# Half of g and all of y rounded to bf16 on GpSimd and turned by DMA, in a quantised feed-forward kernel

## The diff under test

From tile 2 to tile 27 ("halved"), TensorE transposes only the first 512 columns of the rounded g; GpSimd makes the other 512 bf16 integers (g_q), and a DMA transpose writes them straight into g_t. The rounded y is bf16 as well, made on GpSimd (y_q) from the f32 that ScalarE writes, and a DMA transpose writes it straight into y_t, so that VectorE's cast falls away from pair 3 on. ScalarE issues the loads of x from quad 4 on and the stores of quads 0 to 4, each a whole quad. The matrices of the first eight tiles are gathered directly, and the others are loaded three quads ahead, in two halves placed between the DMA transposes. On VectorE, h_scale and o_scale are one multiplication for a pair, each scale's ring is longer, and the steps for y stand together ahead of a pair's tiles. On TensorE the product for y stands ahead of the product with w2 in a step. The diff, cut to its core:

```diff
-    DIRECT = 6
+    DIRECT = 8
     RING = 4
     TURNED = 3
+    HALVED = 2, 28
+    GROUPS = 4
+    SPLIT = 4 * P
...
+        y_q = sb("y_q", [P, 2, 2 * D], BF16)
...
+        g_q = sb("g_q", [P, RING, H - SPLIT], BF16)
...
+        def halved(s):
+            return not isinstance(s, int) or HALVED[0] <= s < HALVED[1]
...
+            def load_mix(quad, samples):
+                sp.wait_ge(y_ready, 2 * quad - 2)
+                for j in samples:
+                    rows = mix_dram.rearrange("(n j) c d -> j c n d", j=SPT)[j][:, QUAD * quad:QUAD * (quad + 1), :]
+                    diag = mix[quad % 2][C * j:C * j + C, :].rearrange("c (k p) -> c k p", k=QUAD)
+                    sp.dma_start(diag[:, :, C * j:C * j + C], rows).then_inc(mix_in[quad % 2], 16)
             def turn_pair(pair, n):
-                sp.wait_ge(y_int_ready, pair + 1 - TURNED)
-                sp.wait_ge(y_int_ready, pair + 1 - TURNED)
+                sp.wait_ge(y_q_ready, pair + 1 - TURNED)
+                sp.wait_ge(h_ready, 2 * pair - 2)
+                sp.wait_ge(h_ready, 2 * pair - 2)
                 sp.sem_inc(turn_issued, 1)
-                sp.dma_start_transpose(y_turned[:, n, :].rearrange("p (c q) -> p c q", q=P),
-                                       y_int[:, n, :]).then_inc(y_turned_in, 16)
...
+                sp.dma_start_transpose(y_t[:, n, :].rearrange("p (c q) -> p c q", q=P),
+                                       y_q[:, n, :]).then_inc(y_t_ready[n], 16)
+            def turn_half(s, k):
+                sp.wait_ge(g_q_ready, s + 1 - HALVED[0])
+                sp.wait_ge(g_q_ready, s + 1 - HALVED[0])
+                sp.sem_inc(turn_issued, 1)
+                sp.dma_start_transpose(g_t[:, k, SPLIT:H].rearrange("p (c q) -> p c q", q=P),
+                                       g_q[:, k, :]).then_inc(g_turned_in[k], 16)
...
+            load_mix(3, range(SPT))
             turn_pair(3, 1)
-            load_mix(3, 1)
...
+            turn_half(2, 2)
+            turn_half(3, 3)
+            for quad in range(1, QUADS - 1):
+                turn_pair(2 * quad + 2, 0)
+                if quad + 3 < QUADS:
+                    load_mix(quad + 3, range(SPT // 2))
+                turn_half(QUAD * quad, 0)
+                if quad + 3 < QUADS:
+                    load_mix(quad + 3, range(SPT // 2, SPT))
+                turn_half(QUAD * quad + 1, 1)
+                turn_pair(2 * quad + 3, 1)
+                turn_half(QUAD * quad + 2, 2)
+                turn_half(QUAD * quad + 3, 3)
+            store(QUAD * (QUADS - 3), QUAD)
+            for first, count in ((TILES - 8, 2), (TILES - 6, 2), (TILES - 4, 2), (TILES - 2, 1), (TILES - 1, 1)):
+                store(first, count)
+            sp.wait_ge(stored, 16 * (QUADS - 2 + 5))
...
+            gather(range(0, DIRECT - 2))
             pool.wait_ge(cond_col_ready, 1)
             nc.gpsimd.indirect_dma_start(
                 out=mix_samples[:, :], out_offset=None, in_=cond_w.rearrange("s c d -> s (c d)"),
                 in_offset=bass.IndirectOffsetOnAxis(ap=cond_col[:, :], axis=0)).then_inc(samples_in, 16)
+            gather(range(DIRECT - 2, DIRECT))
...
+            def whole_half(k):
+                nc.gpsimd.tensor_scalar(g_q[:, k, :], g_mag[:, k, SPLIT:H], -MAGIC, 1.0,
+                                        ALU.add, ALU.mult).then_inc(g_q_ready, 1)
+            def whole_pair(n):
+                nc.gpsimd.tensor_scalar(y_q[:, n, :], y_mag[:, n, :], -MAGIC, 1.0,
+                                        ALU.add, ALU.mult).then_inc(y_q_ready, 1)
...
+            with pool.Fori(0, QUADS // 2 - 1):
+                for odd in (1, 0):
+                    for k in range(QUAD):
+                        if k % 2 == 0:
+                            pool.wait_ge(y_mag_ready, mixed)
+                            pool.reg_add(mixed, mixed, 1)
+                            whole_pair(k // 2)
+                        pool.wait_ge(g_inv_ready, scaled)
+                        pool.reg_add(scaled, scaled, 1)
+                        round_tile(QUAD * odd + k, k)
+                        pool.wait_ge(g_mag_ready, rounded)
+                        pool.reg_add(rounded, rounded, 1)
+                        whole_half(k)
...
-                for c in range(HK):
+                for c in range(SPLIT // P if halved(s) else HK):
                     ins = nc.tensor.transpose(turned[:, c * P:(c + 1) * P],
                                               halves(g_mag[:, k, c * P:(c + 1) * P]), ident[:, :])
                 ins.then_inc(gt_ps_ready, 1)
...
+                if halved(s):
+                    pe.wait_ge(g_turned_in[k], 16 * quad + 16)
...
-            def step(i, k, stage1_n=None, parity=0):
-                s = QUAD * i + k
-                up(s, k, 2 * i + k // 2)
-                down(s - 4, k)
+            def step(quad, k, stage1_n=None, parity=0):
+                s = QUAD * quad + k
+                up(s, k, quad)
                 if stage1_n is not None:
-                    mix_pair(i + 1, parity, stage1_n)
+                    mix_pair(quad + 1, stage1_n, parity)
+                down(s - 4, k, quad - 1)
                 turn(s - 2, (k - 2) % RING)
...
-            def pair_step(pair, n):
+            def pair_step(pair, p4):
                 dve.wait_ge(y_max_done, pair + 1)
-                nc.vector.tensor_scalar(y_step[:, 2 * n:2 * n + 2], y_max[:, 2 * n:2 * n + 2], EPS, INV_QMAX,
-                                        ALU.max, ALU.mult).then_inc(y_step_done, 1)
-            def pair_inv(pair, n):
+                for e in range(2):
+                    ins = nc.vector.tensor_scalar(y_at(p4, unit, e, 1), y_at(p4, top, e, 1), EPS, INV_QMAX,
+                                                  ALU.max, ALU.mult)
+                ins.then_inc(y_step_done, 1)
+            def pair_inv(pair, p4):
                 dve.wait_ge(y_step_done, pair + 1)
-                nc.vector.reciprocal(y_inv[:, 2 * n:2 * n + 2], y_step[:, 2 * n:2 * n + 2]).then_inc(y_inv_ready, 1)
...
-            def copy_pair(pair, n):
...
-                else:
-                    dve.wait_ge(y_turned_in, 16 * (pair + 1 - TURNED))
-                    nc.vector.tensor_copy(y_t[:, n, :], y_turned[:, n, :]).then_inc(y_t_ready, 1)
-            def tile_max(s, k):
...
+            def copy_pair(pair):
+                dve.wait_ge(yt_ps_ready, pair + 1)
+                nc.vector.tensor_scalar(y_t[:, pair % 2, :], yt_ps[:, 0:2 * D], -HALF_OFFSET, None,
+                                        ALU.add).then_inc(y_t_ready[pair % 2], 16)
...
-            def tile_o_scale(s, k):
-                nc.vector.tensor_scalar(o_scale_of(s, k), g_max[:, k:k + 1], EPS, w2_unit[:, :],
-                                        ALU.max, ALU.mult).then_inc(o_scale_done, 1)
...
+            def out_scales(p4, e=0, count=4):
+                nc.vector.tensor_tensor(y_at(p4, out_scale, e, count), y_at(p4, unit, e, count),
+                                        w_means[:, e:e + count], ALU.mult).then_inc(scales_ready, 1)
+            def result(s, t8, scaled):
...
-            def stage1_step(i, k, pair, n):
-                s = QUAD * i + k
-                if not isinstance(s, int) or s >= 4:
-                    result(s - 4, k)
-                tile_max(s, k)
-                copy_pair(pair - 1, 1 - n)
-                pair_max(pair, n)
-                pair_step(pair, n)
-                tile_step(s, k)
-                pair_inv(pair, n)
-                tile_inv(s, k)
-                pair_h_scale(1 - n)
-                tile_o_scale(s, k)
+            def finished(quad, k, odd):
+                result(QUAD * (quad - 1) + k, QUAD * (1 - odd) + k, 2 * quad + 1 + k // 2)
+            def tile_scales(s, t8):
+                tile_max(s, t8)
+                tile_step(s, t8)
+                tile_inv(s, t8)
...
             with dve.Fori(0, QUADS // 2 - 1) as i:
-                for quad in (2 * i + 1, 2 * i + 2):
-                    for n in range(2):
-                        stage1_step(quad, 2 * n, 2 * quad + 2 + n, n)
-                        step(quad, 2 * n + 1)
-            copy_pair(2 * QUADS - 1, 1)
-            pair_h_scale(1)
+                for odd in (1, 0):
+                    quad = 2 * i + 2 - odd
+                    for k in range(QUAD):
+                        if k % 2 == 0:
+                            pair_scales(2 * quad + 2 + k // 2, 2 * (1 - odd) + k // 2)
+                        finished(quad, k, odd)
+                        tile_scales(QUAD * quad + k, QUAD * odd + k)
+                        if k % 2 == 1:
+                            out_scales(2 * (1 - odd) + k // 2)
...
-            def round_pair(pair, n):
...
-                if not isinstance(pair, int) or pair >= TURNED:
-                    for e in range(2):
-                        ins = nc.scalar.activation(y_int[:, n, e * D:(e + 1) * D], y_ps[:, e * D:(e + 1) * D],
```

(132 more changed lines are left out.)

212 lines of the change are left out of this document (82 added, 130 removed).

## What the kernel has to compute

```python
# x (128, 32, 256), conditions (128,), cond weights (200, 32, 32), w1 (1024, 256), w2 (256, 1024), all f32
def _act_quant(x):
    scale = 127.0 / jnp.clip(jnp.max(jnp.abs(x), axis=-1, keepdims=True), EPS)
    return jnp.clip(jnp.round(x * scale), -128.0, 127.0) / scale
def _weight_quant(w):
    scale = 1.0 / jnp.clip(jnp.mean(jnp.abs(w)), EPS)
    return jnp.clip(jnp.round(w * scale), -1.0, 1.0) / scale
def _bitlinear(x, w):   # in value: _act_quant(x) times _weight_quant(w) transposed
    ...
y = jnp.einsum('bct,bcd->bdt', x, weights[conditions])
g = gelu_tanh(_bitlinear(y, w1))
out = x + _bitlinear(g, w2)
```

## The kernel as it stood

| | before |
|---|---|
| median time | 108.71 us |
| profiled execution: time, span | 108.67 us, 106.9 us |
| TensorE matmul busy | 95.3 us (89%) |
| VectorE busy | 92.6 us (87%) |
| ScalarE busy | 83.4 us (78%) |
| GpSimd busy | 46.1 us (43%) |
| maximum of g, VectorE | x32, 1212 ns each |
| gelu, ScalarE | x32, 1125 ns each |
| rounding of g, GpSimd | x31, 1119 ns each |
| copy of the turned g, ScalarE | x29, 1028 ns each |
| maximum of y, VectorE | x16, 684 ns each |
| o_scale, VectorE | x32, 204 ns each |
| DMA transpose, issue to landing | 2.5 us median |

### Profiler output for the unedited kernel

The page is one execution under the profiler, slowest core; times in us unless marked ns, Lnnn a source line. Parts: engine busy times, 40 slices in busy tenths (PEclk is TensorE's granted clock), DMA queues, the critical chain, the costliest instruction groups (busy, mean ns, idle before and its releaser), DMA issues.

```text
span 106.9 us, 2653 instructions
## 1 busy us (share of the span) xinstructions
PE 95.3 (89%) x773; PEld 67.7 (63%) x773; DVE 92.6 (87%) x270; ACT 83.4 (78%) x112; POOL 46.1 (43%) x56
## 2 busy tenths in 40 slices
PE   4975685969799999999999999999999999798990
PEld 1433363646567777777777777776777776566770
DVE  5267879899699998998999999989999999599981
ACT  4026979398898988989797979797979797996710
POOL 6577706542525352625262525352535344435400
PEclk9999999999999999999999999999999999999999
DMA  0997465555713854275328343843314140403025
GB/s 11 305 300 242 161 232 172 156 140 112 227 24 76 269 61 118 52 192 174 101 51 272 88 104 77 234 128 76 94 53 108 39 122 25 135 12 107 0 98 196
DMA packets 21731, 13.75 MB, mean 129 GB/s; under 512 B 11668, under 2 KB 20980, under 8 KB 21724
## 3 DMA queue, kind: packets, MB, share of 16 engines
q1 hardware_dynamic: 21244, 13.05, 43.3%
q0 software_dynamic: 336, 0.62, 1.8%
q10 hardware_dynamic: 144, 0.00, 0.1%
HBM read 7.34 MB, written 4.62 MB: 112 GB/s over the span
## 4 chain that ended last, share of the span: by engine, by line
PE 49%; DMA 12%; DVE 9%; issue 8%; ACT 7%; POOL 7%; SPq 3%; POOLq 1%; ACTq 0%; DVEq 0%
PE h_ps L417 15%; PE gt_ps L442 8%; PE y_ps L406 8%; PE yt_ps L458 7%; PE o_ps L458 7%; POOL mix_rows L334 6%; DMA mix_samples<-in_cond_w,cond_col 5%; DMA mix<-mix_dram 3%; ACT g L798 3%; ACT g_t L807 3%; PE h_ps L458 3%; DVE g_max L593 2%; DMA y_turned<-y_int 2%; DMA mix_dram<-mix_samples 2%; PE h_ps L476 2%
## 5 line engine op out<-in xcount | busy, mean ns | idle before, releaser
L356 POOL TENSOR_SCALAR g_mag<-g,g_inv 128x1024 f32<-128x1024 f32 x31 | 34.7, 1119 | 46.5 <-DVE g_inv L611 46.5
L593 DVE TENSOR_REDUCE g_max<-g 128x1 f32<-128x1024 f32 x32 | 38.8, 1212 | 0.8 <-ACT g L798 0.7
L798 ACT ACTIVATE g<-h_ps,h_scale 128x1024 f32<-128x1024 f32 x32 | 36.0, 1125 | 0.6 <-PE h_ps L417 0.6
L417 PE MATMUL h_ps<-w_t,y_t 128*128 128x512 bf16 x128 | 32.9, 379 | 0.6 <-ACT w_t L826 0.6
L807 ACT ACTIVATE g_t<-gt_ps 128x1024 bf16<-128x1024 f16 x29 | 29.8, 1028 | 2.7 <-PE gt_ps L442 2.4
L406 PE MATMUL y_ps<-x_all,mix 128*128 (+1 forms) x64 | 17.0, 387 | 3.0 <-ACT mix L821 1.1
L442 PE MATMUL gt_ps<-ident,g_mag 128*128 128x128 f16 x240 | 18.3, 219 | 1.2 <-ACT g_t L807 0.6
L442 PEld LDWEIGHTS gt_ps<-ident,g_mag 128*128 128x128 f16 x240 | 15.7, 98 | 4.1 <-POOL g_mag L356 1.8
L417 PEld LDWEIGHTS h_ps<-w_t,y_t 128*128 128x128 bf16 x128 | 11.2, 98 | 8.5 <-ACT w_t L826 0.8
L782 ACT ACTIVATE y_int<-y_ps,y_inv 128x256 int16<-128x256 f32 x26 | 10.9, 470 | 6.0 <-DVE y_inv L575 6.0
L458 PE MATMUL yt_ps<-w_t,g_t 128*128 128x256 bf16 x112 | 14.5, 273 | 0.0
(11 more groups left out here) (79 smaller groups left out, 72.2 us busy)
## 6 DMA issues: line engine op xcount, KB each, us to landing
out<-x_all SPq DMA_DIRECT2D x15, 256.0 KB, 2.2
x_all<-in_x SPq DMA_DIRECT2D x7, 512.0 KB, 3.6
w_in<-in_w SPq DMA_DIRECT2D x2, 512.0 KB, 4.4
w_in<-in_w SPq DMA_DIRECT2D x4, 256.0 KB, 3.3
x_all<-in_x SPq DMA_DIRECT2D x2, 256.0 KB, 4.9
mix_dram<-mix_samples SPq DMA_DIRECT2D x1, 384.0 KB, 2.9
mix<-mix_dram SPq DMA_DIRECT2D x24, 16.0 KB, 1.7
out<-x_all SPq DMA_DIRECT2D x2, 128.0 KB, 1.9
```

The costliest lines, as they stand in the source:

```text
L356: nc.gpsimd.tensor_scalar(g_mag[:, k, :], g[:, k, :], g_inv[:, k:k + 1], MAGIC, ALU.mult, ALU.add).then_inc(g_mag_ready, 1)
L417: ins = nc.tensor.matmul(h_ps[k % 2][:, n * HALF:(n + 1) * HALF], y_t[:, k // 2, (k % 2) * D + c * P:(k % 2) * D + (c + 1) * P], w1_t[:, c ...
L593: nc.vector.tensor_reduce(g_max[:, k:k + 1], g[:, k, :], AX.X, ALU.max, apply_absolute_value=True).then_inc(g_max_done, 1)
L798: nc.scalar.activation(g[:, k, :], h_ps[k % 2][:, :], ACT.Gelu_apprx_tanh, scale=h_scale[:, k:k + 1]).then_inc(g_ready, 1)
```

## Forecast, written ahead of the run

The prediction had TensorE leading before the change and VectorE binding sooner after it, at 4.95 us a pair. 108.7 us less 3.6 plus 0.5 for SyncE's stalls gave 105.6 us, range 102.6 to 110.5.

## Timing with the edit

Change in run time: +1.7%.

The changed kernel takes 110.73 us (median of 4 runs, 110.37 to 111.37) against 108.78 us beside it: a ratio of 1.0173, 95% interval 1.0103 to 1.0242. It is slower, by 1.0 to 2.4%; whether by more than 2% is not decided. Its profiled execution took 110.91 us with a span of 109.2 us; that of before took 108.67 and 106.9.

The account below looks back on a forecast made before the run.

Parts of the forecast that it names:

- TensorE's saving: On TensorE, halving the transposes of 26 tiles takes a pair from 5.23 to about 4.78 us, 5.9 us if nothing else binds.
- 3.6 us: Over 13 pairs, the gain left once VectorE binds sooner than TensorE: about 0.28 us a pair.
- the step that failed: On VectorE, a pair was estimated at 4.95 us, not 4.6, because its small steps now wait for one another.
- the danger: SyncE's transposes and matrix loads, 9.1 us in a 9.9 us quad, fit with some stalls, costing perhaps 0.5 us in all.
- its other outcome: SyncE stalls on late g_q or y_q: quad about 11.2 us instead of 10.5, six quads, 113 us; slower 0.24.
- the sum: Whole kernel: 108.7 us less 3.6 plus 0.5 for SyncE's stalls gives 105.6; the opening counted nothing.
- the prediction had 3.9: On GpSimd, a pair goes from 2.24 us to about 3.9, estimated by element count, under VectorE's 4.95 but close.

## Afterwards

### Why the prediction was wrong

The prediction was 105.6 us, faster. The kernel came out slower by 1.0 to 2.4%. The main cause is that VectorE, and not TensorE, sets the pace of the changed kernel: its work on a pair of tiles takes 5.34 us where the prediction had 4.95, so the time that the halving of g saves on TensorE does not shorten the kernel, while the late DMA transposes of g lengthen it. A stretch of slow clock comes on top, whose cause is open.

**TensorE's saving was sized rightly and did not arrive.** The prediction had a pair of tiles on TensorE fall from 5.23 to about 4.78 us. With VectorE's maximum of g cut to half its columns and the DMA transposes of g left out, both in one run, the pair was 4.78 us and the kernel took 101.44 us against 108.71. In the changed kernel itself the pair is 5.34 us, where it was 5.28 before: nothing was won over the long steady part, for which the prediction took off 3.6 us. Two things stand in front of TensorE.

**The first is VectorE, and this is the step that failed.** The prediction put VectorE's pair at 4.95 us: 4.6 us after its work had become less, and 0.35 us because its small steps now stand one behind the other. It is 5.34. That VectorE sets the pair was tested by halving its maximum of g alone: the kernel took 107.50 us instead of 110.73. The 4.6 us were right as a count of work. The instructions of one pair last 5.89 us in sum before and 5.20 after, 0.69 less, and VectorE's pair before, 5.25 us from start to start (58.50 to 63.75), less 0.69 is 4.56. What was too small is the price of lost overlap: 5.34 less 4.56 is 0.78 us, more than twice the 0.35, and more still if VectorE's 5.25 us before held short waits for TensorE. VectorE's timeline of the changed kernel over one pair (start us, us, engine, line, operation):

```profile
57.28 0.68 DVE L604 TENSOR_REDUCE top<-y_ps 128x2 f32<-128x512 f32 x1
58.00 0.21 DVE L610 TENSOR_SCALAR unit<-top 128x1 f32<-128x1 f32 x2
58.24 0.17 DVE L616 RECIPROCAL inverse<-unit 128x2 f32<-128x2 f32 x1
58.54 0.48 DVE L654 SCALAR_TENSOR_TENSOR x_all<-o_ps,out_scale,x_all 128x256 f32 x1
58.94 1.21 DVE L631 TENSOR_REDUCE top<-g 128x1 f32<-128x1024 f32 x1
60.18 0.15 DVE L636 TENSOR_SCALAR unit<-top 128x1 f32<-128x1 f32 x1
60.37 0.16 DVE L641 RECIPROCAL inverse<-unit 128x1 f32<-128x1 f32 x1
60.65 0.48 DVE L654 SCALAR_TENSOR_TENSOR x_all<-yt_ps,out_scale,x_all 128x256 f32 x1
61.05 1.21 DVE L631 TENSOR_REDUCE top<-g 128x1 f32<-128x1024 f32 x1
62.29 0.15 DVE L636 TENSOR_SCALAR unit<-top 128x1 f32<-128x1 f32 x1
62.48 0.16 DVE L641 RECIPROCAL inverse<-unit 128x1 f32<-128x1 f32 x1
62.56 0.14 DVE L645 TENSOR_TENSOR out_scale<-unit,w_means 128x4 f32<-128x4 f32 x1
62.62 0.68 DVE L604 TENSOR_REDUCE top<-y_ps 128x2 f32<-128x512 f32 x1
```

From 57.28 to 62.62 there is no gap in which VectorE waits for another engine's work that the profile names, and it adds up to 5.34 us. A step that needs the one just before it starts 0.19 us after it (60.18 to 60.37), or 0.24 us where that step is two instructions (58.00 to 58.24); one that does not, 0.06 to 0.08 us after it (62.48 to 62.56 to 62.62). The result starts 0.19 to 0.30 us behind the reciprocal in front of it, and what sets that is not shown. The maximum of y until the next result takes 1.26 us here (57.28 to 58.54), and the maximum of g 1.71 us (58.94 to 60.65), 2.97 us together; in the pair after it they take 1.17 and 1.62, 2.79 us. In a run with the order of before (maximum, maximum, small steps alternating) the same instructions took 2.43 us. So the serial order costs VectorE 0.36 to 0.54 us a pair. Most of what is left of the 0.78 us is in the steps that went. They had run partly under their neighbours, as VectorE's timeline of the kernel before shows:

```profile
59.74 0.15 DVE L602 TENSOR_SCALAR g_step<-g_max 128x1 f32<-128x1 f32 x1
59.81 0.20 DVE L606 TENSOR_SCALAR o_scale<-g_max,w_unit 128x1 f32<-128x1 f32 x1
59.93 0.16 DVE L611 RECIPROCAL g_inv<-g_step 128x1 f32<-128x1 f32 x1
...
61.85 0.28 DVE L589 CAST y_t<-y_turned 128x512 bf16<-128x512 int16 x1
62.05 0.68 DVE L565 TENSOR_REDUCE y_max<-y_ps 128x2 f32<-128x512 f32 x1
```

The cast lasts 0.28 us, but the next instruction starts 0.20 us after it; the two o_scale steps last 0.20 us each and held the next one up by 0.12 and 0.13. Leaving them out gives back 0.45 us, not 0.68. Whether the serial order can be avoided here is open: the run with the old order made ScalarE wait for y's scale and took 122.38 us, since everything else in the kernel is arranged for an early y.

The Trainium skill, in the page "VectorE: DVE Perf Modes", section "Rules for kernel authors", says of chained operations: "Minimize op *count*, not sems". This case does not bear it out. 27 VectorE instructions went, more waits between neighbours came, and the pair did not get shorter (5.34 us, before 5.28); a step of one or two columns that waits for its neighbour starts 0.19 us after it, where others start after 0.06 to 0.08. The measurement decides.

**The second is the DMA transposes of g, and what they cost was mis-sized too.** The prediction named SyncE's queue as the danger, added 0.5 us for it, and in its other outcome had every quad longer. It is neither. With the transposes of g left out and the rest kept, the ratio to the kernel before was 0.9967, against 1.0173 for the changed kernel: 2%, about 2.2 us. With the halving undone, so that TensorE did all the transposes again, it was 1.0011: 1.6%, about 1.8 us. The clock, of which more below, has a part in both: among executions with the same granted clock of 0.984 the two differences are 1.8 and 0.8 us. The loss comes as halts and not in every pair. TensorE's timeline of the changed kernel where the second one comes, with the SyncE queue around it:

```profile
40.59 3.71 SPq L263 DMA_TRANSPOSE g_t<-g_q  x2
...
42.40 0.40 ACTq L835 DMA_DIRECT2D x_all<-in_x  x1
...
44.82 1.03 PE L497 MATMUL o_ps<-w_t,g_t 128*128 128x256 bf16 x8 [0.74 <-issue]
...
48.47 1.03 PE L497 MATMUL yt_ps<-w_t,g_t 128*128 128x256 bf16 x8 [1.53 <-issue]
```

The two products with w2 begin after 0.74 and 1.53 us of idle time that the profile puts down to nothing on the engines. Those products are the ones that wait for a turned half, and the transposes were late here: the one issued at 40.59 landed after 4.1 us, just ahead of the product at 44.82, and the one issued behind it, at about 42.3, after 6.1 us, just ahead of the product at 48.47. A line on the landings of g's transposes in the changed kernel:

```profile
DMA to landing us min/median/max: 2.4/2.4/6.1
```

Half of them land in 2.4 us; between 40 and 50 us the median is 4.2 and the load of x issued at 42.40 takes 5.5 us, where the median of such loads is 3.8. Without these transposes no pair after the fourth is longer than 5.45 us; with them single pairs took 6.3 us. Loading x in four pieces instead of one changed nothing (ratio 1.0162), so it is not the size of that one load. That it is the sum of the traffic is likely but not shown by a run. The Trainium skill says in "DMA: Bandwidth & Descriptors", section "Issuing engines are not separate DMA queues", that transfers started by different engines run on the same 16 DMA engines and interleave; this case agrees in that the load issued by ScalarE and the transposes issued by SyncE were in flight together and both took longer than their medians.

These halts are also the limit behind VectorE. With the maximum of g halved and the transposes kept, VectorE was busy for 7.35 us of 10, but the pair was still 5.23 us and the kernel took 107.50 us; with the transposes left out as well it was 4.78 and 101.44.

**A stretch of slow clock was in no term of the sum.** All four executions of the changed kernel have a mean granted clock of 0.984. In the profiled one it is one stretch at 0.50 (1.2 GHz), from 28.4 to 31.8 us:

```profile
28.00:29.00 1.00, 1.00 (x9) 0.78 (x8) 0.86 (x3) 0.70 (x1) 1.00 (x2) 0.69 0.02 3
29.00:30.00 1.00, 1.00 (x8) 0.66 (x7) 0.59 (x3) 0.19 (x1) 0.88 (x2) 0.50 0.64 128
30.00:31.00 1.00, 1.00 (x4) 0.45 (x3) 1.00 (x2) 1.00 (x3) 0.00 (x0) 0.50 0.64 129
31.00:32.00 1.00, 1.00 (x7) 0.58 (x5) 0.54 (x3) 0.62 (x2) 0.68 (x2) 0.60 0.37 73
```

TensorE had stood idle for 1.88 us, until 26.94 us, waiting for ScalarE's rounding of pair 3. Tile 5 is 1.43 us behind the kernel before at this point; in the profiles of three runs at full clock here (without the transposes of g, with the product with w2 first, without the halving) it was 0.1 to 0.6 us behind. So the slow stretch is worth 0.8 to 1.4 us at this point. The kernel before has it in some executions too, though not in its profiled one: 8 of the 32 that were taken beside the experiments, on two chips, have a mean granted clock of 0.984 and a median of 109.56 us, against about 108.7 for the others. At that clock, then, the changed kernel is 1.2 us slower than the kernel before and not 1.95, and the other 0.8 us go with the clock. What brings it on is open. The profiled execution without the transposes of g had the same order, the same idle time and no slow stretch, and in the profiles of three others it lay near 10 us, ahead of the steady part. Nor is it shown to come with the halving: with the halving undone 7 of 10 executions had that granted clock.

**What the change did win.** In the kernel before, VectorE waits once near the end for a turned y:

```profile
93.01 0.29 DVE L589 CAST y_t<-y_turned 128x512 bf16<-128x512 int16 x1 [1.23 <-DMA y_turned<-y_int]
```

With y turned straight into y_t this wait is gone, and from tile 27 to tile 31 the lag of the changed kernel, by the starts of the maximum of g, shrinks from 2.72 to 1.55 us. It was left out of the sum. But 0.7 us of it are lost again between VectorE's last result and the end of the span, where SyncE issues the last four stores one behind the other.

**Taken together**, two things make the kernel slower, of about equal size. One is the halving of g. It freed TensorE in a kernel where VectorE's pair, at 5.3 us with the halving and without it, is as long as TensorE's undivided one, and it paid with transposes that landed late. Undone alone, it brought the ratio back to 1.0011, and among executions with the same granted clock of 0.984 it gave back 0.8 of the 1.2 us. The other goes with the clock, another 0.8 us: the stretch of slow clock, which all four executions of the changed kernel have, as have a quarter of those of the kernel before; that the change brings it on is not shown. The 0.4 us that are left are within the scatter of single executions.

### What to carry to other kernels

Where two engines are within a few per cent of each other, as TensorE at 5.23 and VectorE at 5.25 us a pair, price the change on the second one from its timeline, start to start, with the waits of the new order in it, and not from its list of durations. An instruction that runs under its neighbours gives back less than its duration when it goes, here 0.45 us for 0.68. Work that moves from a busy engine to DMA gets a latency that can grow with what else is in flight, here from 2.4 to 6.1 us: ask how often the landing has to be in time, and what stands in order behind it. Look at the granted clock of every execution of both kernels before a difference of 1 or 2% is put down to the change. And relieve both suspects in one run: each relief alone gave 107.5 and 108.9 us here, the two together 101.4.

### What was not expected of the hardware

- A DMA transpose of 128x512 elements, with a median of 2.4 us from issue to landing, took up to 6.1 us beside a 512 KB load, other transposes and matrix loads, where the DMA engines' share was 0.79.
- A step of one column on VectorE that needs the one just before it starts 0.19 us behind it, one that does not after 0.06 to 0.13 us.
- The granted clock differed between executions of one and the same kernel: a mean of 0.984 in 8 of 32 executions of the kernel before, near 1.00 in the others, and 0.9 us between the medians of the two groups.
- GpSimd's rounding of 512 columns from f32 to bf16 took 617 ns each, where half of its 1119 ns for 1024 columns would be 560. With two roundings of each kind and one of y a pair costs GpSimd 4.1 us, where the prediction had 3.9.
- ScalarE's copy of 512 columns took 0.60 us where that of 1024 took 1.03.
